# Routing of the second expert layer: the last two batches' addresses, and the last batch's counts, move from GpSimd to VectorE

### Which function is being tuned?

```python
x = x + 0.5 * _L0_ffn_ref(_layernorm(x), ...)
x = x + _L0_attn_ref(_layernorm(x), ...)      # 16 heads of 64
x = x + 0.5 * _L0_ffn_ref(_layernorm(x), ...)
x = x + 0.5 * _L1_ffn_ref(_layernorm(x), ...) # experts, first
x = x + _L1_attn_ref(_layernorm(x), ...)      # 16 heads of 8, called a1
x = x + 0.5 * _L1_ffn_ref(_layernorm(x), ...) # experts, second, called m2

def _L1_ffn_ref(x, Wg, bg, W1, W2, W3):
    E, TOPK, CAP_F = 8, 2, 1.25
    xt = x.reshape(-1, d); T = xt.shape[0]
    capacity = int(T / E * CAP_F)                       # 640
    gate_logits = xt @ Wg + bg
    top_v, top_i = jax.lax.top_k(gate_logits, TOPK)
    expert_label = jax.nn.one_hot(top_i, E).sum(axis=1)
    seq = jnp.cumsum(expert_label, axis=0) * expert_label
    valid = (seq > 0) & (seq <= capacity)
    flat_idx = jnp.where(valid, jnp.arange(E)[None, :] * capacity + seq - 1, E * capacity)
    # rows go to their slots, each expert computes silu(d W1) * (d W2) @ W3 on its slots
    ...
    routing_w = jax.nn.softmax(top_v, axis=-1)
    y = (routing_w[:, :, None] * sel).sum(axis=1)
```

### What was edited?

For batches B - 2 and B - 1 the addresses are formed on VectorE (`settle`) and not on GpSimd; for B - 1 the counts are made on VectorE too. GpSimd takes the power of B - 1 right after the counts of B - 2, and waits for `settle` before the transfers of B - 2. In all batches both choices of a token are handled by one instruction on a tile twice as wide, one operation subtracts `dump` from `base` once at the start, and the softmax weights come from `tanh` of half the difference of the logits, where they came from `exp`, an addition and a reciprocal.

```diff
                 # GpSimd, behind the last quad
-                        route_on.count(pool, B - 2)
-                        route_on.address(pool, B - 2)
+                        route_on.count(pool, nc.gpsimd, B - 2)
                         route_on.power(pool, B - 1)
                         route_on.rows(pool, B - 1)
                         route_on.send(pool, B - 2)
-                        route_on.count(pool, B - 1)
-                        route_on.address(pool, B - 1)
                 # VectorE: in the quads, then behind the last
-                                route_on.weights(dve, n // G4 - 2)
+                                route_on.within(dve, n // G4 - 2)
...
                         route_on.stats(dve, B - 1)
-                        route_on.weights(dve, B - 2)
+                        route_on.settle(dve, B - 2)
                         route_on.last_rows(dve)
                         route_on.biased(dve, B - 1, ps[1])
                         for k in range(7):
                             route_on.choose(dve, B - 1, k)
-                        route_on.weights(dve, B - 1)
+                        route_on.count(dve, nc.vector, B - 1)
+                        route_on.settle(dve, B - 1)
                 # ScalarE, in places()
-                nc.scalar.activation(ex[:, tiles(b)], s1[:, tiles(b)], ACT.Exp).then_inc(e_ok, 1)
+                nc.scalar.activation(lean[:, tiles(b)], s1[:, tiles(b)], ACT.Tanh, scale=-0.5).then_inc(e_ok, 1)
                 # address(), GpSimd, batches 0 to B - 3
-                link(pool, nc.gpsimd.tensor_scalar(POS[:], POS[:], dump[:], None, ALU.subtract))
...
-                for k, OH in ((0, OH1[b % 2]), (1, OH2[b % 2])):
-                    link(pool, nc.gpsimd.tensor_tensor(TMP[:], OH[:], POS[:], ALU.mult))
-                    fold(pool, q1[:], TMP, ALU.add)
-                    link(pool, nc.gpsimd.tensor_copy(idx[b % 2][:, k, :], q1[:]))
...
+                link(pool, nc.gpsimd.tensor_tensor(hit[:], OH[b % 2][:], POS[:].unsqueeze(2).broadcast_to([P, 4, TOPK, E]),
+                                                   ALU.mult))
...
+            def settle(dve, b):
+                ...
+                dve.wait_ge(seq_ok, b + 1)
+                nc.vector.tensor_tensor(POSL[:], SEQ[b % 2][:], each(base[:]), ALU.add).then_inc(settled, 1)
+                after(1)
+                nc.vector.scalar_tensor_tensor(POSL[:], SEQ[b % 2][:], float(CAP), POSL[:], ALU.is_le, ALU.mult).then_inc(settled, 1)
+                after(2)
+                nc.vector.tensor_tensor(hit[:], OH[b % 2][:], POSL[:].unsqueeze(2).broadcast_to([P, 4, TOPK, E]),
+                                        ALU.mult).then_inc(settled, 1)
+                after(3)
+                nc.vector.tensor_reduce(placeL[:], hit[:], AX.X, ALU.add).then_inc(settled, 1)
+                after(4)
+                nc.vector.tensor_scalar(idx[b % 2][:], placeL[:], dump[:], None, ALU.add).then_inc(settled, 1)
+                dve.wait_ge(e_ok, b + 1)
+                nc.vector.tensor_scalar(buf[:, :, W_MORE], lean[:, T], 0.5, None, ALU.mult).then_inc(settled, 1)
+                nc.vector.tensor_scalar(buf[:, :, W_SECOND], lean[:, T], -0.25, 0.25, ALU.mult, ALU.add).then_inc(settled, 1)
             def send(pool, b, first=0, end=4):
+                if b == B - 2:
+                    pool.wait_ge(settled, 7)
```

More of the change, by code:

```diff
@@ L1294, in _ @@
                             if g == 0 and b >= 2:
-                                route_on.count(pool, b - 2)
+                                route_on.count(pool, nc.gpsimd, b - 2)
                             elif g == 1 and b >= 2:
@@ L1807, in router @@
             xn = [sbuf(ctx, f"{tag}rows{i}", [P, 4, ROW]) for i in range(2)]
-            idx = [sbuf(ctx, f"{tag}idx{i}", [P, TOPK, 4], I32) for i in range(2)]
+            idx = [sbuf(ctx, f"{tag}idx{i}", [P, 4, TOPK], I32) for i in range(2)]
             XO = sbuf(ctx, f"{tag}XO", [P, 512])
@@ L1814, in router @@
             LG, SEQ = ([sbuf(ctx, f"{tag}{n}{i}", [P, 4, E]) for i in range(2)] for n in ("LG", "SEQ"))
[L1815 to L1819, removed]
+            L2, EQ, POS = (sbuf(ctx, f"{tag}{n}", [P, 4, E]) for n in ("L2", "EQ", "POS"))
+            OH, TMP = ([sbuf(ctx, f"{tag}{n}{i}", [P, 4, TOPK, E]) for i in range(2)] for n in ("OH", "TMP"))
+            OH1, OH2 = ([OH[i][:, :, k, :] for i in range(2)] for k in range(TOPK))
+            POSL = sbuf(ctx, f"{tag}POSL", [P, 4, E])
+            placeL = sbuf(ctx, f"{tag}placeL", [P, 4, TOPK])
+            fits = [sbuf(ctx, f"{tag}fits{i}", [P, 4, E]) for i in range(2)]
+            place = sbuf(ctx, f"{tag}place", [P, 4, TOPK])
+            H4 = sbuf(ctx, f"{tag}H4", [P, 4, TOPK, 4])
+            H2 = sbuf(ctx, f"{tag}H2", [P, 4, TOPK, 2])
             CUM = sbuf(ctx, f"{tag}CUM", [P, TILES + 1, E])
@@ L1825, in router @@
             ones = sbuf(ctx, f"{tag}ones", [P, P])
-            m1, m2, r1, ex, s1, d1 = (sbuf(ctx, f"{tag}{n}", [P, TILES]) for n in ("m1", "m2", "r1", "ex", "s1", "d1"))
-            (sent0, sent1, kept, w_in, made, xn_ok, turned_ok, xo_ok, l_ok, lg_ok, lab_ok, cum_ok, seq_ok, e_ok, rc_ok,
+            m1, m2, r1, s1, lean = (sbuf(ctx, f"{tag}{n}", [P, TILES]) for n in ("m1", "m2", "r1", "s1", "lean"))
+            (sent0, sent1, kept, w_in, made, settled, xn_ok, turned_ok, xo_ok, l_ok, lg_ok, lab_ok, cum_ok, seq_ok, e_ok, fit_ok,
              pick_ok, chain) = sems(
-                ctx, f"{tag}r", "sent0", "sent1", "kept", "w_in", "made", "xn_ok", "turned_ok", "xo_ok", "l_ok", "lg_ok", "lab_ok",
-                "cum_ok", "seq_ok", "e_ok", "rc_ok", "pick_ok", "chain")
+                ctx, f"{tag}r", "sent0", "sent1", "kept", "w_in", "made", "settled", "xn_ok", "turned_ok", "xo_ok", "l_ok", "lg_ok", "lab_ok",
+                "cum_ok", "seq_ok", "e_ok", "fit_ok", "pick_ok", "chain")
             sent = (sent0, sent1)
@@ L1852, in constants @@
                                         pattern=[[1, P]], channel_multiplier=-1).then_inc(made, 1)
-                pool.wait_ge(made, 6)
+                nc.gpsimd.tensor_scalar(base[:], base[:], dump[:], None, ALU.subtract).then_inc(made, 1)
+                pool.wait_ge(made, 7)
             def keep(sp, b):
@@ L1919, in each @@
                 return v.unsqueeze(1).broadcast_to([P, 4, E])
[L1921 to L1925, removed]
             def choose(dve, b, part):
@@ L1945, in choose @@
                     after(4)
-                    nc.vector.tensor_tensor(OH1[b % 2][:], EQ[:], wide(r1, T), ALU.is_equal).then_inc(pick_ok, 1)
+                    nc.vector.tensor_tensor(OH1[b % 2], EQ[:], wide(r1, T), ALU.is_equal).then_inc(pick_ok, 1)
                     nc.vector.tensor_copy(xn[b % 2][:, :, CHOICE], r1[:, T]).then_inc(pick_ok, 1)
@@ L1949, in choose @@
                     after(6)
-                    nc.vector.scalar_tensor_tensor(L2[:], OH1[b % 2][:], -3e38, LG[b % 2][:], ALU.mult, ALU.add).then_inc(pick_ok, 1)
+                    nc.vector.scalar_tensor_tensor(L2[:], OH1[b % 2], -3e38, LG[b % 2][:], ALU.mult, ALU.add).then_inc(pick_ok, 1)
                     after(7)
@@ L1961, in choose, with count @@
                     after(11)
-                    nc.vector.tensor_tensor(OH2[b % 2][:], EQ[:], wide(r1, T), ALU.is_equal).then_inc(pick_ok, 1)
+                    nc.vector.tensor_tensor(OH2[b % 2], EQ[:], wide(r1, T), ALU.is_equal).then_inc(pick_ok, 1)
                 elif part == 6:
                     after(12)
-                    nc.vector.tensor_tensor(LAB[:, T], OH1[b % 2][:], OH2[b % 2][:], ALU.add).then_inc(pick_ok, 1)
+                    nc.vector.tensor_tensor(LAB[:, T], OH1[b % 2], OH2[b % 2], ALU.add).then_inc(pick_ok, 1)
                     nc.vector.tensor_tensor(s1[:, T], m2[:, T], m1[:, T], ALU.subtract).then_inc(pick_ok, 1)
-            def count(pool, b):
-                pool.wait_ge(pick_ok, 14 * b + 14)
+            def count(queue, engine, b):
+                queue.wait_ge(pick_ok, 14 * b + 14)
                 for t in range(4 * b, 4 * b + 4):
                     if t > 0:
-                        pool.wait_ge(lab_ok, t)
-                    nc.gpsimd.tensor_tensor(CUM[:, t + 1, :], CUM[:, t, :], LAB[:, t, :], ALU.add).then_inc(lab_ok, 1)
+                        queue.wait_ge(lab_ok, t)
+                    engine.tensor_tensor(CUM[:, t + 1, :], CUM[:, t, :], LAB[:, t, :], ALU.add).then_inc(lab_ok, 1)
             def ranks(pe, b, bank):
@@ L1987, in places, with within @@
                 act.wait_ge(pick_ok, 14 * b + 14)
-                nc.scalar.activation(ex[:, tiles(b)], s1[:, tiles(b)], ACT.Exp).then_inc(e_ok, 1)
-            def weights(dve, b):
-                T = tiles(b)
+                nc.scalar.activation(lean[:, tiles(b)], s1[:, tiles(b)], ACT.Tanh, scale=-0.5).then_inc(e_ok, 1)
+            def within(dve, b):
                 dve.wait_ge(seq_ok, b + 1)
[L1993 to L1997, removed]
```

(36 more changed lines are left out.)

### What does the profiler show before the change?

One profiled execution on the slowest core, in us unless ns is written; L12 is line 12 of the kernel. 1 busy time (PEld: TensorE's weight loads), 2 busy tenths in 40 slices (PEclk: granted clock), 3 DMA queues, 4 the chain that ended last, 5 costly groups with the idle time before them and its releaser, 6 DMA issues. The chain is left out here.

```text
span 1749.6 us, 31534 instructions
## 1 busy us (share of the span) xinstructions
PE 1471.8 (84%) x10538; PEld 1090.6 (62%) x10538; DVE 1211.7 (69%) x4774; ACT 1115.9 (64%) x2673; POOL 793.0 (45%) x1104
## 2 busy tenths in 40 slices
PE   6869999999999999967830994799999999981895
PEld 5746666666666666646730993566666666651795
DVE  6747777777777777757650673699999999971452
ACT  5757777777777777745420341688888888860341
POOL 3435555555555555532545365111533453235365
PEclk9979999999999999998865997699999999995898
DMA  3900000000000000000102453000000000001452
GB/s 118 216 20 1 1 2 1 1 1 2 1 1 1 2 1 1 1 15 19 56 26 67 93 105 67 1 1 7 18 9 13 20 15 4 9 11 45 98 106 29
DMA packets 75937, 52.87 MB, mean 30 GB/s; under 512 B 6712, under 2 KB 69946, under 8 KB 75776
## 3 DMA queue, kind: packets, MB, share of 16 engines
q1 hardware_dynamic: 58784, 39.44, 8.2%
q0 software_dynamic: 15616, 10.23, 4.3%
q10 hardware_dynamic: 1376, 1.18, 0.2%
HBM read 28.25 MB, written 26.26 MB: 31 GB/s over the span
## 5 line engine op out<-in xcount | busy, mean ns | idle before, releaser
L796 POOL TENSOR_TENSOR a0prob<-a0prob,a0inv 128x512 f32<-128x512 f32 (+3 forms) x512 | 350.5, 720 | 320.8 <-DVE a0inv L1032 320.8
L961 ACT ACTIVATE a0prob<-a0prob,a0nm 128x512 f32<-128x512 f32 (+3 forms) x512 | 281.4, 552 | 20.1 <-DVE a0nm L1025 18.7
L1526 ACT ACTIVATE a1prob<-a1prob,a1nm 128x384 f32<-128x384 f32 (+3 forms) x512 | 252.2, 553 | 6.5 <-DVE a1nm L1633 5.3
L1633 DVE CUSTOM_DVE_ANT_0 a1prob<-a1ps,a1bias 128x256 f32<-128x256 f32 (+3 forms) x512 | 228.8, 485 | 14.4 <-issue 14.3
L1025 DVE CUSTOM_DVE_ANT_0 a0prob<-a0ps,a0bias 128x512 f32<-128x512 f32 (+3 forms) x512 | 230.5, 483 | 1.1 <-issue 1.1
L1352 PE MATMUL a1pt<-ident,a1prob 128*128 128x128 f32 x1280 | 198.4, 285 | 30.9 <-DVE a1PT L1642 21.1
L1352 PEld LDWEIGHTS a1pt<-ident,a1prob 128*128 128x128 f32 x1280 | 145.9, 144 | 72.4 <-DVE a1PT L1642 37.4
L840 PE MATMUL a0pt<-ident,a0prob 128*128 128x128 f32 x1280 | 180.1, 279 | 4.7 <-POOL a0prob L796 3.9
L840 PEld LDWEIGHTS a0pt<-ident,a0prob 128*128 128x128 f32 x1280 | 140.5, 141 | 48.4 <-POOL a0prob L796 17.4
L848 PE MATMUL a0pm<-a0PT,a0V 128*64 128x512 f32 (+3 forms) x1024 | 156.9, 442 | 0.0
L1038 DVE COPY a0PT<-a0pt 128x256 f32<-128x256 f32 (+1 forms) x256 | 136.9, 555 | 14.3 <-PE a0pt L840 14.2
(11 more groups left out here) (408 smaller groups left out, 3555.6 us busy)
## 6 DMA issues: line engine op xcount, KB each, us to landing
m1w<-in_W SPq DMA_DIRECT2D x24, 256.0 KB, 3.5
m2w<-in_W SPq DMA_DIRECT2D x24, 256.0 KB, 3.6
slots<-blank SPq DMA_DIRECT2D x16, 330.0 KB, 8.1
m1in<-slots SPq DMA_DIRECT2D x8, 330.0 KB, 3.3
m2in<-slots SPq DMA_DIRECT2D x8, 330.0 KB, 3.6
skew<-a0rows SPq DMA_DIRECT2D x1, 2056.0 KB, 9.8
a0bias<-skew SPq DMA_DIRECT2D x1, 2048.0 KB, 8.4
summed<-x SPq DMA_DIRECT2D x8, 256.0 KB, 2.3
```

What stands on the lines that cost most here:

```text
L796: c = nc.gpsimd.tensor_tensor(s, s, inv[n % 2][a][:, i:i + 1].broadcast_to([P, (i + 1) * P]), ALU.mult)
L961: nc.scalar.activation(s, s, ACT.Exp, bias=negmax[n % 2][a][:, i:i + 1], scale=-1.0, accum_out=total[n % 2][a][:, i:i + 1]).then_inc(exp_o ...
L1526: nc.scalar.activation(s, s, ACT.Exp, bias=negmax[n % 2][a][:, i:i + 1], scale=-1.0).then_inc(exp_ok, 1)
L1633: nc.vector.tensor_tensor_reduce(out=prob[n % 2][a][:, START[i]:START[i] + w], in0=bank[:, at:at + w], in1=bias[:, n % G4 * G4 + a, S - w: ...
```

### How long did it take before?

| | |
|---|---|
| time, median of 3 | 1751.86 us |
| time of the profiled execution | 1751.62 us, span 1749.6 us |
| busy PE / DVE / ACT / POOL | 84% / 69% / 64% / 45% of the span |
| span of the attention's end discussed here | about 1570 to 1610 us |

### What did the forecast say?

One chain through VectorE and GpSimd at the attention's end was taken as the bound: its end 10.2 us earlier, the 7.66 us barrier kept, 1 us from the hidden batches, giving 1740.5 us, range 1736.5 to 1745.

### What happened to the run time?

The edit saved 0.9% of the run time.

The changed kernel takes 1735.11 us (median of 4, 1734.35 to 1736.45) against 1751.54 us before (median of 4 beside it, 1750.14 to 1754.31): 16.4 us less, ratio 0.991, 95% interval 0.9892 to 0.9928. The profiled execution took 1736.45 us, its span is 1734.5 us. It is faster, as forecast, but by more than the range held.

A forecast was written before the change was run, and what follows sets the result against it.

The forecast's parts named there:

- The direction and the mechanism: Attention's end: GpSimd's order lengthens the VectorE-GpSimd chain twice, and the change takes both out; faster 0.92.
- VectorE still ends last: Attention's end: VectorE ends at 1592.1, after GpSimd's eight transfers of B - 2, which end near 1590.
- the wait of 7.66 us: Between attention's end and the next block's first transfer: the barrier's 7.66 us stays and what follows moves as a whole.
- VectorE's 10.2: Attention's end: VectorE ends at 1592.1, 10.2 us before GpSimd's old end at 1602.32.
- VectorE's own chain: Last batch: choices at 1588.3, counts about 0.9 us, ranks 1.35, settling 1.5; VectorE ends at 1592.1.
- The last choice: Last batch, VectorE: with the power earlier, normalising, logits and choices come 4.7 us earlier, the last choice at 1588.3.
- the counts: Last batch: counts on VectorE add about 0.9 us, as four dependent operations.
- the seven operations of an address chain: VectorE, batch B - 2: seven small operations, estimated at 1.5 us with a gap for each dependence.
- the ranks: Last batch, after the counts: the ranks take 1.35 us, as in the kernel before.
- The hidden batches: VectorE drops two small operations a batch in the hidden batches: at most 1 to 2 us, counted as 1.
- The way to a slower kernel: ScalarE, six hidden batches: if tanh lacks exp's table, two 1.28 us loads each, 15.4 us, about 1756 us; slower 0.05.

### Why was the prediction too small?

**The direction and the mechanism held.** The kernel became faster because GpSimd's addresses and counts at the end of the second attention left the path: the end of GpSimd's last operation went from 24.57 us behind the last batch's statistics to 12.22 us behind them (1602.32 - 1577.75 and 1588.10 - 1575.88), 12.35 us earlier, and the next block's first transfer came 12.53 us earlier with it. Put together from kernels that take the change in steps: the new form alone, with its shorter chain of addresses, gives 4.75 us of this stretch; the power first and the last batch's counts and addresses on VectorE 4.92 more; the addresses of the batch before on VectorE the last 2.86. The shares hold in this order only.

**The step that failed: "VectorE still ends last", and the wait of 7.66 us stays behind it.** The prediction put VectorE's end at 1592.1 and GpSimd's near 1590 in the time of the kernel before, took the later one, and carried the whole wait of 7.66 us over from behind GpSimd. But 4.6 us of that wait is GpSimd's own drain at the end of the block; VectorE's drain is over within 0.05 us of its last operation. With GpSimd ending at 1588.10 the drain is over near 1592.8, long after VectorE's end at 1589.59. Three runs show it outright. With 2.45 us of additional work at VectorE's end the stretch stayed at 19.67 us; with one memset of 0.10 us at GpSimd's end, waiting for VectorE's last operation, it grew from 19.70 to 21.52 us. And where VectorE was made to end the block, by putting the power behind the transfers of the batch before, only 2.87 us lay between its last operation and the next block's first transfer, not 7.66. The term is therefore GpSimd's, 1602.32 to about 1590, and worth 12.3 us, not VectorE's 10.2; measured were 12.5.

This step explains 2.1 to 2.3 us of the miss, and not the whole of it: the forecast was 1740.5 us, put right here it would have been some 1738.4, and 1735.11 was measured. By the stretch alone the kernel would have come out near 1739.0 us (1751.54 - 12.53), inside the stated range and with the step just as wrong. What lies beyond is the 3.9 us of the last paragraph of this part.

**VectorE's own chain was sized well.** The last choice was forecast 4.7 us earlier and came 5.0 earlier; the counts took 0.77 us for 0.9; the seven operations of an address chain about 1.35 us for 1.5; the ranks 1.36 for 1.35. None of it set the end. It would have, had the power been put behind the transfers of the batch before, an order that neither kernel has: with that alone moved in the changed kernel VectorE ended the block, the stretch was 28.40 us and the kernel took 1747.86 us against 1751.33 before. Taken alone, on the kernel before, the earlier power changed nothing (1749.85 against 1750.48 us, interval 0.9988 to 1.0009): the last choice came early and the counts still waited behind the transfers. Two causes that lie in series on one engine and on another have to go together.

**The hidden batches gave nothing.** One microsecond was counted for two operations fewer on VectorE per batch. From the first to the last normalised turn of the attention (a1OTn) the kernel took 389.97 us before and 389.92 after, both at a mean granted clock of 0.99. Where the clock was 1.00 it took 386.4 us in the old form (the kernel before with the power moved) as in the new (the changed kernel with the extra work on VectorE, and that with the memset).

**The tables.** The way to a slower kernel, two table loads for each hidden batch, did not happen: six loads in the whole program before and six after, and none between the attention's exponentials, among which the tanh of the six hidden batches lie. The Trainium skill, page "ScalarE: Activation LUTs", section "Table sets: the hidden batching unit", lists tanh in the set of exp; the trace agrees.

**What is left of the 16.4 us.** The stretch explains 12.5 us, just beside the smaller edge of the interval (0.9928 is 12.6 us). Some 1.8 us of the rest were already there in the profiles at the first rows of the second feed-forward layer (784.1 and 782.3 us), ahead of any work that the change touches. What runs up to there scatters without the change too: over the eight profiles of this study that layer began anywhere from 782.3 to 788.6 us, with the kernel before at 784.1; the hidden attention took between 386.4 and 390.0 us, as just told with the clock; and 23 runs of the kernel before on one chip lay between 1745.64 us (mean granted clock 0.929) and 1757.81 us (0.922). The changed kernel with the extra work on VectorE, whose stretch is the same, came out 14.7 us ahead, with an interval of 10.2 to 17.5. The new form alone, in GpSimd's old order, gave 3.75 us for a stretch shorter by 4.75, so no gain outside the stretch showed. The profiled pair leaves nothing over: of the 15.1 us between the two spans 1.87 lie ahead of the stretch, 12.53 in it and 0.70 behind it (139.6 and 138.9 us, where the eight profiles run from 137.7 to 140.1). And over the seven kernels that were measured against the one before, the time fell by up to 3.9 us more and by up to 2.9 us less than the stretch (1743.69 us against 1750.48 with the addresses of the batch before back on GpSimd, whose stretch was 9.67 us shorter). That the remaining 3.9 us are scatter is therefore likely, not shown.

### What carries over to other kernels?

Before one adds a wait that was seen behind one engine to the end of another, one should look at what the wait is made of: a program block closes with a drain on each engine, and these are not alike. At the end of this block 4.6 us stand behind GpSimd's last operation, whatever it is, and 0.05 us behind VectorE's. So GpSimd should be done with such a block early, its last work belongs on an engine with a short drain, and the end of the block is the later of the engines' ends, each with its own drain. This holds for blocks like this one: in two other blocks of the same program GpSimd's drain was short (next part), so the drain is to be read off for each block. Where two engines pass work to each other in series, an early start on one gives nothing until the queue of the other is clear.

### What did the runs show of the hardware?

GpSimd's drain at the end of the attention's block lasts 4.63 to 4.64 us where it begins behind the last operation, be that an arithmetic operation or a memset of 0.10 us, and ends 4.66 us behind an indirect transfer that was its last operation. VectorE's, ScalarE's and TensorE's drains in this block (0.2 to 0.4, 0.32 and 1.11 us) end within 0.05 us of those engines' last operations. What GpSimd does in that time is not in the trace.

The other blocks of the kernel before set a bound to this. Where GpSimd had issued indirect transfers in the block, its drain ended 4.65 us behind its last operation (second feed-forward layer) and 4.0 us behind it (experts of the first layer); in the last block the drain took 3.97 us. Where it had issued none, in the first attention and in the block ahead of it, the drain ended 0.07 us behind its last operation. In the first attention the 4.09 us of the drain are GpSimd's own last work:

```profile
762.88 5.46 POOL L796 TENSOR_TENSOR a0prob<-a0prob,a0inv 128x512 f32<-128x512 f32 x8 [3.35 <-DVE a0inv L1032]
```

```profile
L788 POOLq DRAIN  x1: 4087/4087/4087, 764.3 to 764.3; - x1
```

The long drain thus goes with blocks in which GpSimd issues indirect transfers. That these are its cause is not shown, as no run took them out of a block.
